# First tile of x split over both load queues, and M1's wide product moved ahead of three groups of transposes

**Profile.** The page is one execution under the profiler, slowest core; times in us unless marked ns, Lnnn a source line. Parts: engine busy times, 40 slices in busy tenths (PEclk is TensorE's granted clock), DMA queues, the critical chain, the costliest instruction groups (busy, mean ns, idle before and its releaser), DMA issues.

```text
span 68.2 us, 1139 instructions
## 1 busy us (share of the span) xinstructions
PE 63.8 (94%) x404; PEld 57.3 (84%) x404; DVE 44.1 (65%) x147; ACT 29.6 (43%) x64; POOL 3.9 (6%) x16
## 2 busy tenths in 40 slices
PE   3999999999999999999999999999999999999900
PEld 3988999788999998888789999888998989796800
DVE  4106974990479860573797845999689869976410
ACT  0707994990689519589110003103010322557720
POOL 4500003000004300000000000000000000000000
PEclk9999999999999999999999999999999999999998
DMA  0899999999992000000000000000000000076674
GB/s 0 270 379 263 352 327 267 312 433 399 275 254 37 0 0 0 0 0 10 10 0 0 0 0 0 0 0 0 0 0 0 10 0 0 0 289 240 239 294 167
DMA packets 7329, 8.24 MB, mean 121 GB/s; under 512 B 4036, under 2 KB 4296, under 8 KB 7196
## 3 DMA queue, kind: packets, MB, share of 16 engines
q1 hardware_dynamic: 6892, 7.52, 35.2%
q10 hardware_dynamic: 432, 0.66, 2.7%
HBM read 6.07 MB, written 2.10 MB: 120 GB/s over the span
## 4 chain that ended last, share of the span: by engine, by line
PE 93%; ACT 1%; issue 0%; DVE 0%
PE c L787 16%; PE t L698 12%; PE c L698 7%; PE w L708 7%; PE w L712 7%; PE w L716 7%; PE w L877 5%; PE w L744 4%; PE c L761 3%; PE c L708 3%; PE c L712 3%; PE c L716 3%; PE w L813 3%; PE c L813 3%; PE c L797 3%; PE w L827 1%
## 5 line engine op out<-in xcount | busy, mean ns | idle before, releaser
L787 PE MATMUL c<-Q,xT 128*128 128x204 f32 x64 | 11.9, 337 | 0.0
L787 PEld LDWEIGHTS c<-Q,xT 128*128 128x128 f32 x64 | 10.9, 190 | 0.1
L332 ACT ACTIVATE expd<-shifted 128x32 f32<-128x32 f32 (+2 forms) x8 | 1.8, 220 | 11.1 <-DVE shifted L550 11.1
L575 DVE SCALAR_TENSOR_TENSOR gated<-picked,inv,c 128x128 f32<-128x128 f32 (+1 forms) x24 | 6.4, 322 | 0.2
L698 PE MATMUL t<-ident,gated 128*128 128x128 f32 (+1 forms) x24 | 4.2, 277 | 0.0
L364 ACT CAST gatedT_hi<-t 128x512 fp32r<-128x512 f32 x2 | 1.2, 585 | 6.9 <-PE t L698 6.9
L698 PEld LDWEIGHTS t<-ident,gated 128*128 128x128 f32 (+1 forms) x24 | 2.8, 130 | 1.6 <-DVE gated L575 1.0
L744 PE MATMUL w<-gatedT 128*128 128x128 f32 x12 | 2.9, 435 | 1.1 <-DVE gatedT L613 1.1
L589 DVE SCALAR_TENSOR_TENSOR xT<-c,bcol,xT 128x512 f32<-128x512 f32 x4 | 2.9, 747 | 1.5 <-PE c L716 1.5
L877 PE MATMUL w<-ppT,c1W_sb 128*128 128x68 f32 x32 | 3.7, 274 | 0.0
L877 PEld LDWEIGHTS w<-ppT,c1W_sb 128*128 128x128 f32 x32 | 3.7, 192 | 0.0
(11 more groups left out here) (151 smaller groups left out, 152.2 us busy)
## 6 DMA issues: line engine op xcount, KB each, us to landing
out_dram<-out_sb SPq DMA_DIRECT2D x7, 256.0 KB, 2.0
f0W_sb<-in_L_ffn_W_base_dram SPq DMA_DIRECT2D x1, 1024.0 KB, 7.2
x_sb<-in_x_dram SPq DMA_DIRECT2D x1, 1024.0 KB, 7.9
c1W_sb<-in_L_cond_W_dram SPq DMA_DIRECT2D x1, 1024.0 KB, 11.1
x_sb<-in_x_dram ACTq DMA_DIRECT2D x2, 256.0 KB, 3.9
x_sb<-in_x_dram SPq DMA_DIRECT2D x2, 256.0 KB, 4.4
c0B_sb<-in_L_cond_B_dram SPq DMA_DIRECT2D x1, 256.0 KB, 3.1
c0A_sb<-in_L_cond_A_dram SPq DMA_DIRECT2D x1, 256.0 KB, 8.1
```

The costliest lines, as they stand in the source:

```text
L575: last = nc.vector.scalar_tensor_tensor(out=gated[:, tiles[k], 0:e * R].rearrange("p (e r) -> p e r", r=R), in0=pk[:, k, :].unsqueeze(2).t ...
L787: last = nc.tensor.matmul(cbank[i // TPB][:, o:o + NQ], xT[:, c, i * P:(i + 1) * P], Q[:, c, :], start=(c == 0 and i % TPB == 0), stop=(c ...
```

**Timings so far.**

| what | value |
|---|---|
| time, median of 3 (lowest to highest) | 70.01 us (69.77 to 70.16) |
| the profiled execution's own time | 70.08 us |
| its span in the trace | 68.2 us |
| TensorE matmul busy | 63.8 us, 94% |
| TensorE weight load busy | 57.3 us, 84% |
| VectorE busy | 44.1 us, 65% |
| ScalarE busy | 29.6 us, 43% |
| share of TensorE in the chain that ended last | 93% |
| mean granted TensorE clock | 0.997 |

**Task.**

```python
# layer 0
Bx = einsum('bni,bri->bnr', x, c0B[ids0])          # rank 16, one adapter per batch row
c  = einsum('bnr,bor->bno', Bx, c0A[ids0])
logits = c @ f0Wr.T                                # 8 experts, top 2
h   = einsum('nd,erd->ner', c, f0A) * combine[:, :, None]
x   = x + c @ f0W.T + f0b + 2 * einsum('ner,eor->no', h, f0B)
# layer 1
base = x @ c1W.T;  logits = x @ c1Wr.T + 5 * onehot(ids1)       # 8 experts, top 2
z = base + 2 * lora(x, gates, c1A, c1B)
x = x + sum_e gates2[e] * lora_e(z, f1A, f1B)                   # 4 experts, top 2
```

**Change tried.** The first tile of x is loaded in two halves of 256 columns, one on each queue, ahead of c0B, and it is transposed and split ahead of c0B. M1's wide product stands directly behind f0W's transposes; the transposes of f0A, the small rows, the rows and tiles x4 and x5 stand behind it, then the narrow product, x6, x7 and the first logits. ScalarE copies M1's high half ahead of f0A and the rows, and M1's narrow half behind x4 and x5. The load of x4 to x7 is cut in two.

```diff
-    SPLITS = ["c0B", "x0", "x1", "x2", ...
+    SPLITS = ["x0", "c0B", "x1", "x2", ...
 def _(sp):
+            sp.dma_start(x_sb[:, 0, 0:D // 2], x_tok[:, 0, 0:D // 2]).then_inc(ld["x0"], 16)
             sp.dma_start(c0B_sb[:, :], er_rows(c0B)).then_inc(ld["c0B"], 16)
...
-            sp.dma_start(x_sb[:, HALF:TILES, :], x_tok[:, HALF:TILES, :]).then_inc(ld["xh1"], 16)
+            sp.dma_start(x_sb[:, 4:6, :], x_tok[:, 4:6, :]).then_inc(ld["x45"], 16)
+            sp.dma_start(x_sb[:, 6:8, :], x_tok[:, 6:8, :]).then_inc(ld["x67"], 16)
 def _(act):
-            act.dma_start(x_sb[:, 0, :], x_tok[:, 0, :]).then_inc(ld["x0"], 16)
+            act.dma_start(x_sb[:, 0, D // 2:D], x_tok[:, 0, D // 2:D]).then_inc(ld["x0"], 16)
...
+            x_tile(0)
             t = take("c0B")
             nc.scalar.copy(c0BT[0][:, :, :], cols(t, ER)).then_inc(hi_ready, 1)
-            for i in range(HALF):
+            for i in range(1, HALF):
                 x_tile(i)
...
             H_half(0)
+            act.wait_ge(m1_wide_done, 1)
+            nc.scalar.copy(M1[0][:, :], wide[1][:, :]).then_inc(hi_ready, 1)
             t = take("f0A")
...
-            act.wait_ge(m1_wide_done, 1)
-            nc.scalar.copy(M1[0][:, :], wide[1][:, :]).then_inc(hi_ready, 1)
+            x_tile(4)
+            x_tile(5)
             act.wait_ge(m1_narrow_done, 1)
             nc.scalar.copy(M1_narrow[:, :], cbank[3][:, 0:N0]).then_inc(narrow_ready, 1)
-            x_tile(4)
-            x_tile(5)
 def _(dve):
+            x_tile(0)
             low_T("c0B", c0BT[1][:, :, :], c0BT[0][:, :, :], ER)
...
-            for i in range(HALF):
+            for i in range(1, HALF):
                 x_tile(i)
 def _(pe):
-            pe.wait_ge(ld["c0B"], 16)
-            done("c0B", transposes(fill("c0B"), C, lambda c: c0B_sb[:, c * P:(c + 1) * P]))
             for i in range(HALF):
-                pe.wait_ge(ld[f"x{i}"], 16)
+                pe.wait_ge(ld[f"x{i}"], 32 if i == 0 else 16)
                 x_tile(i)
+                if i == 0:
+                    pe.wait_ge(ld["c0B"], 16)
+                    done("c0B", transposes(fill("c0B"), C, lambda c: c0B_sb[:, c * P:(c + 1) * P]))
...
             for j in range(C):
                 f0W_T(j)
+            chunks = [f"fW{j}" for j in range(C)]
+            pe.wait_ge(setup_step, 5)
+            pe.wait_ge(hi_ready, split_count("c0A"))
+            last = split_products(wide[1][:, :], ..., True, True, "c0A", chunks, chunks)
+            last.then_inc(m1_wide_done, 1)
             pe.wait_ge(ld["f0A"], 16)
...
             done("rows", last)
-            chunks = [f"fW{j}" for j in range(C)]
-            pe.wait_ge(hi_ready, split_count("c0A"))
-            last = split_products(wide[1][:, :], ..., True, True, "c0A", chunks, chunks)
-            last.then_inc(m1_wide_done, 1)
+            pe.wait_ge(ld["x45"], 16)
+            x_tile(4)
+            x_tile(5)
             pe.wait_ge(repacked, 1)
...
             last.then_inc(m1_narrow_done, 1)
-            pe.wait_ge(ld["xh1"], 16)
-            x_tile(4)
-            x_tile(5)
+            pe.wait_ge(ld["x67"], 16)
+            x_tile(6)
             pe.wait_ge(narrow_ready, 1)
+            x_tile(7)
             log0(0)
-            x_tile(6)
-            x_tile(7)
```

More of the change, by code:

```diff
@@ L66, in adaln_ffn_two_layers @@
     XS = [f"x{i}" for i in range(TILES)]
-    SPLITS = ["c0B", "x0", "x1", "x2", "x3", "fW0", "c0A", "fW1", "fW2", "fW3", "H0", "M1", "x4", "x5", "x6", "x7", "f0B", "a0", "H1", "f1B", "a1", "m0",
+    SPLITS = ["x0", "c0B", "x1", "x2", "x3", "fW0", "c0A", "fW1", "fW2", "fW3", "H0", "M1", "x4", "x5", "x6", "x7", "f0B", "a0", "H1", "f1B", "a1", "m0",
               "m1", "m6", "m7"]
@@ L158, in adaln_ffn_two_layers @@
         tbank = [bank("t0"), bank("t1"), *cbank]
-        ld = {k: sem("ld_" + k) for k in ("c0B", "x0", "x1", "x2", "x3", "xh1", "c0A", "f0W", "f0A", "rows", "ids",
+        ld = {k: sem("ld_" + k) for k in ("c0B", "x0", "x1", "x2", "x3", "x45", "x67", "c0A", "f0W", "f0A", "rows", "ids",
                                           "f0B", "c1W", "c1A", "c1B", "f1B")}
@@ L843, in _ @@
                 f0W_T(j)
+            chunks = [f"fW{j}" for j in range(C)]
+            pe.wait_ge(setup_step, 5)
+            pe.wait_ge(hi_ready, split_count("c0A"))
+            last = split_products(wide[1][:, :], [(er(c0A_split[0], j), er(c0A_split[1], j)) for j in range(C)],
+                                  [part(f0WT, slice(None), j) for j in range(C)], True, True, "c0A", chunks, chunks)
+            last.then_inc(m1_wide_done, 1)
             pe.wait_ge(ld["f0A"], 16)
@@ L852, in _ @@
             done("rows", last)
-            chunks = [f"fW{j}" for j in range(C)]
-            pe.wait_ge(hi_ready, split_count("c0A"))
-            last = split_products(wide[1][:, :], [(er(c0A_split[0], j), er(c0A_split[1], j)) for j in range(C)],
-                                  [part(f0WT, slice(None), j) for j in range(C)], True, True, "c0A", chunks, chunks)
-            last.then_inc(m1_wide_done, 1)
+            pe.wait_ge(ld["x45"], 16)
+            x_tile(4)
+            x_tile(5)
             pe.wait_ge(repacked, 1)
```

**Forecast.** TensorE was taken to bound the kernel, so only waits removed or made count: 0.15 + 0.53 - 0.4, about 0.25 us gained. The forecast was 69.75 us, with a range of 69.35 to 70.3 us.

**After the run.**

| | before | changed |
|---|---|---|
| median of 6 (lowest to highest) | 70.00 us (69.61 to 70.16) | 70.92 us (70.64 to 71.14) |
| the profiled execution's own time | 70.08 us | 70.93 us |
| its span | 68.2 us | 69.1 us |
| share of TensorE in the chain that ended last | 93% | 91% |

The account below looks back on a forecast made before the run.

Parts of the forecast that it names:

- What bounds the kernel: Where the change acts, TensorE bounds the kernel: its chain of waits runs unbroken from the warm-up matmuls on.
- The waits for f0A's and the rows' loads: On TensorE around 13 us: behind M1's wide product these loads have long landed, returning 0.27 + 0.26 = 0.53 us.
- The stall in the wide product: Wide product, started at 12.6 us, waits for ScalarE's and VectorE's halves of f0W; ends 15.8 instead of 15.4, costing about 0.4 us.
- The head: First loads: with x0 split over both queues, x1 has half a tile less in front; about 0.15 us back.
- x0 and c0B merely change places: At the start of the kernel: swapping x0 and c0B was given no cost beside the 0.15 us gain.
- Nothing on the path behind changes: On the path behind the wide product and the transposes after it: no gain or loss added to the sum.
- strongest way to slower: ScalarE's M1 copy ahead of f0A and small rows, narrow half behind two x tiles: two TensorE waits, some 0.3 us; 70.4 us.

**Why the prediction was wrong.**

The forecast was 69.75 us, faster by 0.25 us; the kernel took 70.92 against 70.00 us. The main cause is the new place of M1's wide product. It stands directly behind the transposes whose copies it reads, and its first group of four matmuls runs at the pace of ScalarE's high halves of f0W: 1.72 us in the chain, where it took 0.96 behind the f0A and rows transposes. Two runs show this. With the wide product and ScalarE's copy of M1 put back behind those transposes, and all else as changed, the kernel took 70.27 us beside 70.05 before, a ratio of 1.0021 (0.9973 to 1.0069) instead of 1.0129 (1.0092 to 1.0166). With the wide product left where the change puts it, but one copy of 0.62 us taken out of ScalarE's chain and given to GpSimd, the kernel took 70.47 us beside 70.05, a ratio of 1.0057 (1.0021 to 1.0093), and the group took 1.20 us. The interval of the first run leaves room for a remainder of up to 0.48 us from the other parts of the change.

Point by point:

- **What bounds the kernel** (TensorE, without a break): held. Of the 0.86 us lost ahead of the first product with c1W (at 21.55 us), 0.84 stood at the last matmul.
- **The waits for f0A's and the rows' loads, 0.53 us back once their transposes stand behind the wide product**: held. The eight transposes and the rows took 1.20 us (16.36 to 17.56 us) instead of 1.73.
- **The stall in the wide product, 0.4 us, from the wait for ScalarE's last high half**: the step failed in its size. The product took 3.56 us instead of 2.78, so 0.78 us. The time of the last high half was right, with the later start of f0W's transposes: 13.96 us beside 13.74 + 0.22. But I let the fourth matmul end 0.23 us after it. The wait stands ahead of the weight load too: that began at 14.02 us and took 0.19, and the group ended at 14.52 us, 0.56 us after the copy. So the sum had 0.33 us too little behind the last copy, the most of the 0.38 us that it lacked. Of these 0.33 us the weight load that no longer ran beside a matmul is 0.19, the 0.06 us from the copy's end to its start come on top, and the rest no row explains. With c0A's copy given to GpSimd the last high half was ready at 13.34 us and the group ended at 13.90, again 0.56 us after it. The Trainium skill ("TensorE: Matmul & The Clock Gate", "Step-by-step: what each phase is for") says that matmuls stay in program order and only weight loads are pulled ahead. The order in this trace agrees: f0A's transposes, whose load was issued at 4.30 us and landed 8.2 us later, at 12.5 us, started only at 16.2 us, behind the stalled product, and could fill none of its gaps.
- **The head (x0 split over both queues and handled ahead of c0B), 0.15 us back**: failed. x1's wait for its load did go, 0.20 us, but "x0 and c0B merely change places" overlooked a bank. x3 is transposed into the bank that c0B filled, and c0B is now copied out one tile later, so that x3 waited 0.41 us for c0B's low half; f0W's transposes started 0.22 us later instead of sooner. With x3 in another bank that wait was gone and they started 0.18 us sooner, though c0B's transposes waited 0.26 us for their load in that execution; its ratio, 1.0086 (1.0056 to 1.0117), is not told apart from that of the whole change. The head alone, on the kernel before, cost nothing measurable (ratio 0.9979, 0.9940 to 1.0018): in its trace the same delay of 0.23 us was there, and TensorE waited for the rows' load behind it in any case. The change removed just that wait, so the same delay may count there; the times do not settle it, as the kernel with the head put back had a ratio of 1.0073 (1.0041 to 1.0104), and its interval overlaps that of the whole change.
- **"Nothing on the path behind changes"**: failed, by 0.39 us between 17.56 and 21.55 us. The forecast had this only as its strongest way to slower, two waits of some 0.3 us, and put the first of them down to M1's copy standing ahead of f0A's on ScalarE. The trace shows 0.25 us for x4 and x5 and 0.15 for x7, and another reason for the first: f0A's copy started at 16.88 us, about 0.05 us after its transposes ended (16.20 + 0.63 us), so M1's copy hardly held it. x4 came too soon behind f0A, only the rows' transposes lay between, and it had to wait for f0A's bank; x5 had the same with the small rows, and x7 with the narrow copy, which had two tiles of transposes in front of the wait for it before and has one now. With x4 in another bank the stretch was 0.12 us shorter, too little for the times to show (ratio 1.0080, 1.0032 to 1.0128), and with the wide product back in its place x4 and x5 took 0.87 us again.

The sum of the chain is then +0.22 (head) + 0.78 (product) - 0.53 (loads) + 0.39 (banks and narrow copy) = 0.86 us, beside 0.92 us measured. The forecast's own terms add up to 0.28 us of gain; the distance between the two is made of three parts of like size, 0.37 us in the head, 0.38 in the product and 0.39 behind. The head's part is read from single traces, and the times do not confirm it. What the f0A and rows transposes had done in the kernel before was to fill the time that ScalarE needs for f0W, and to keep a distance between the fills of one bank; the 0.53 us of waiting for loads was the cheaper of the two waits.

**What to carry to other kernels.**

On a full, in-order engine, ask of each piece that is moved what it was covering: here 1.7 us of transposes stood between a producer's copies and their reader. Work out a stall to the end of the reader's group with weight load and matmul both behind the wait, not from the data's arrival plus one matmul. And when an order changes, go through every buffer that is filled twice and compare the distance from its last reader to the next fill; a wait that goes in one place may have been hiding one in another.

**What the runs showed of the hardware that was not expected.**

GpSimd wrote c0A's high half, 128 by 512 elements from float32 to the rounded type with a strided read, in 0.61 us (the trace's spans on GpSimd are rough), and ScalarE took 0.62 us for the same copy. In that execution VectorE's subtraction for c0A, which reads two operands from SBUF, ran from 12.52 us beside GpSimd's next copy (12.37 to 12.98 us) and took 1.01 us; in the changed kernel GpSimd had been done since 11.91 us when it started at 12.63, and it took 0.68. Another subtraction of VectorE, which reads one operand from PSUM, took 0.69 us beside GpSimd's copy and without one alike. This is one execution, and no run varied it by itself. The landing of the first loads differs much from one execution to the next with the same issue order: c0B's transposes began at 4.57 us in the changed kernel and at 4.69 and 4.94 us in two kernels with the same loads, and x2's load landed at 7.45 us in another such execution, while in the changed kernel the transposes of x1 and x2 together were over at 5.48 + 1.29 = 6.77 us. Differences of 0.1 to over 0.6 us are as large as the 0.15 us that the forecast gave the head or larger, and a single profile does not price such a term.
